# Sparse attention: VectorE puts another unit's scan between a replacement and the scan that reads it

## The diff under test

The steps of VectorE are cut anew. `first_eight` scans unit k; the mask acts on unit k - 2; `threshold` takes the second eight of unit k - 1 from its `cut`; the division keeps its lag; `without` makes `negm` and replaces the first eight of unit k. `cut` has two buffers, chosen by the parity of the sparse unit's number. A dense unit's maximum moves into `threshold`, one tick later. The other engines' programs are unchanged.

```diff
--- before.py
+++ after.py
@@ -474,7 +474,7 @@
         kc = s.sb("kc", [P, SEQ])
         vc = s.sb("vc", [P, QT, HD1])
         sb = s.sb("sb", [P, R, SEQ])
-        cut = s.sb("cut", [P, SEQ])
+        cut = s.sb("cut", [P, 2, SEQ])
         w = s.sb("w", [P, R, SEQ])
         wT = s.sb("wT", [P, RT, SEQ])
         m8 = s.sb("m8", [P, R, TOPK])
@@ -543,6 +543,9 @@
         def sparse_no(bi, r, k):
             return (bi * ROUNDS + r) * (2 * HEADS0) + k // BLKU * GROUP + k % BLKU
 
+        def order(k):
+            return (k // BLKU * GROUP + k % BLKU) % 2
+
         @b.sync
         def _(e):
             e.wait_ge(pad, 1)
@@ -731,14 +734,13 @@
             e.sem_inc(dmask, R)
             e.sem_inc(o_ok, 2)
 
-            def largest(bi, r, u, phase):
+            def first_eight(bi, r, u, phase):
+                if dense(u):
+                    return
                 n, z = unit(bi, r, u), u % R
                 e.wait_ge(copied, n + 1 + 2)
                 e.sem_inc(passed, 1)
-                if dense(u):
-                    e.reduce_max(m8[:, z, 0:1], sb[:, z, :], AX_X).then_inc(thr_ok, 1)
-                else:
-                    e.max(m8[:, z, 0:8], sb[:, z, :]).then_inc(dve, 1)
+                e.max(m8[:, z, 0:8], sb[:, z, :]).then_inc(dve, 1)
 
             def mask(bi, r, u, phase):
                 n, z = unit(bi, r, u), u % R
@@ -750,18 +752,25 @@
                     e.scalar_tensor_tensor(w[:, z, 0:CUT], sb[:, z, 0:CUT], m8[:, z, TOPK - 1:TOPK],
                                            sb[:, z, 0:CUT], ALU.is_ge, ALU.mult).then_inc(dmask, 1)
 
-            def next_largest(bi, r, u, phase):
+            def without(bi, r, u, phase):
                 if dense(u):
                     return
-                n, sn, z = unit(bi, r, u), sparse_no(bi, r, u), u % R
+                sn, z = sparse_no(bi, r, u), u % R
                 e.wait_ge(dve, 2 * sn + 1)
                 e.sem_inc(passed, 1)
-                e.match_replace(cut[:], m8[:, z, 0:8], sb[:, z, :], NEG).then_inc(dve, 1)
-
                 e.tensor_scalar(negm[:, z:z + 1], m8[:, z, 0:1], 0.0, -1.0, ALU.max, ALU.mult)
-                e.wait_ge(dve, 2 * sn + 2)
-                e.sem_inc(passed, 1)
-                e.max(m8[:, z, 8:16], cut[:]).then_inc(thr_ok, 1)
+                e.match_replace(cut[:, order(u), :], m8[:, z, 0:8], sb[:, z, :], NEG).then_inc(dve, 1)
+
+            def threshold(bi, r, u, phase):
+                n, z = unit(bi, r, u), u % R
+                if dense(u):
+                    e.wait_ge(copied, n + 1 + 2)
+                    e.sem_inc(passed, 1)
+                    e.reduce_max(m8[:, z, 0:1], sb[:, z, :], AX_X).then_inc(thr_ok, 1)
+                else:
+                    e.wait_ge(dve, 2 * sparse_no(bi, r, u) + 2)
+                    e.sem_inc(passed, 1)
+                    e.max(m8[:, z, 8:16], cut[:, order(u), :]).then_inc(thr_ok, 1)
 
             def divide(bi, r, u, phase):
                 if u % TU != TU - 1:
@@ -784,7 +793,7 @@
                     e.wait_ge(pT_free[j], pT_uses(bi, r, u, phase) + 2)
                 e.sem_inc(o_ok, 1)
 
-            long_ticks(e, BATCH, ROUNDS, U, [(0, largest), (1, mask), (9, divide), (0, next_largest)])
+            long_ticks(e, BATCH, ROUNDS, U, [(0, first_eight), (2, mask), (1, threshold), (9, divide), (0, without)])
 
         @b.gpsimd
         def _(e):
```

## The computation

```python
scores = jnp.einsum('bhqd,bhkd->bhqk', q, k) / np.sqrt(hd).astype(np.float32)
vals, idx = jax.lax.top_k(scores, FACTOR)          # FACTOR = 16
...
sparse = jnp.zeros_like(flat_scores).at[rows, idx.reshape(-1, FACTOR)].set(vals.reshape(-1, FACTOR)).reshape(scores.shape)
attn = jax.nn.softmax(sparse, axis=-1)
out = jnp.einsum('bhqk,bhkd->bhqd', attn, v)
```

## Where the time went without the edit

| what | us |
|---|---|
| time of the profiled execution | 3942.99 |
| its span | 3941.2 |
| stretch 600 to 1200: busy PE / DVE / ACT / POOL | 480.15 / 574.97 / 509.23 / 533.30 |
| stretch 600 to 1200: granted TensorE clock | 0.87 |
| one tile of 20 units, from the division at 1016.60 to that at 1089.18 | 72.58 |
| DVE scan of 128x1024 (L741, L764), replacement (L759) | 1.211, 1.228, 1.208 |
| DVE mask of 128x240 (L750) | 0.484 |
| POOL mask of 128x784, its two instructions (L804, L807) | 2.243, 1.855 |
| end of a ScalarE copy (1021.09) to the scan that reads it (1021.77), behind a division | 0.68 |
| idle time of POOL before L804, whole span | 247.3 |

### Profiler output for the unedited kernel

How to read it: one execution, slowest core, us unless ns; L and a number is a source line. 1 busy time by engine, 2 the same in 40 slices (tenths; PEclk the granted TensorE clock), 3 DMA queues, 4 the chain that set the end, 5 groups by cost and what they waited for, 6 DMA issues and landing times. The chain is left out here.

```text
span 3941.2 us, 81715 instructions
## 1 busy us (share of the span) xinstructions
PE 3124.8 (79%) x22944; PEld 2123.5 (54%) x22945; DVE 2963.3 (75%) x5345; ACT 2438.9 (62%) x4282; POOL 2523.9 (64%) x1424
## 2 busy tenths in 40 slices
PE   7838877777788787788888788866499966599899
PEld 4525544455455555455555555545477744488666
DVE  4449999999999999999999999945533346355444
ACT  2338888888888888887888888853244433122211
POOL 1249889889889888988988988856500046610131
PEclk9968888988878879887888888787699977799999
DMA  4561001141001231001231001026322256522342
GB/s 134 175 121 35 21 24 36 38 73 36 20 24 36 42 69 36 20 24 36 46 65 36 21 24 36 20 100 222 120 84 84 83 163 222 200 76 67 101 142 85
DMA packets 250779, 295.53 MB, mean 75 GB/s; under 512 B 30037, under 2 KB 216149, under 8 KB 250133
## 3 DMA queue, kind: packets, MB, share of 16 engines
q1 hardware_dynamic: 216116, 225.02, 20.1%
q0 software_dynamic: 16608, 49.04, 3.7%
q10 hardware_dynamic: 17664, 16.78, 1.3%
HBM read 144.49 MB, written 146.28 MB: 74 GB/s over the span
## 5 line engine op out<-in xcount | busy, mean ns | idle before, releaser
L804 POOL TENSOR_SCALAR at_w<-at_sb,at_m 128x784 f32<-128x784 f32 x512 | 1148.2, 2243 | 247.3 <-DVE at_m L764 218.7
L622 PE MATMUL at_pT<-ident,at_w 128*128 128x128 f32 x5120 | 844.5, 317 | 327.3 <-ACT at_wT L705 295.4
L622 PEld LDWEIGHTS at_pT<-ident,at_w 128*128 128x128 f32 x5120 | 671.0, 161 | 737.7 <-ACT at_wT L705 506.5
L807 POOL TENSOR_TENSOR at_w<-at_w,at_sb 128x784 f32<-128x784 f32 x512 | 949.6, 1855 | 42.7
L685 ACT ACTIVATE at_sb<-at_pS 128x1024 f32<-128x1024 f32 x640 | 670.4, 1048 | 346.4 <-PE at_pS L610 195.5
L705 ACT ACTIVATE at_wT<-at_pT 128x512 f32<-128x512 f32 x1280 | 707.4, 619 | 8.2 <-PE at_pT L622 7.1
L764 DVE MAX8 at_m<-at_cut 128x8 f32<-128x1024 f32 x512 | 628.8, 1228 | 46.5
L741 DVE MAX8 at_m<-at_sb 128x8 f32<-128x1024 f32 x512 | 620.2, 1211 | 49.4 <-ACT at_sb L685 29.9
L695 ACT ACTIVATE at_w<-at_w,at_negm 128x1024 f32<-128x1024 f32 x512 | 596.9, 1166 | 56.8 <-POOL at_w L807 52.2
L759 DVE MATCH_REPLACE8 at_cut<-at_m,at_sb 128x1024 f32<-128x1024 f32 x512 | 618.6, 1208 | 1.9 <-issue 1.8
L612 PE MATMUL at_pS<-at_k,at_q 96*128 96x512 bf16 x1024 | 348.1, 425 | 67.3 <-issue 37.5
(11 more groups left out here) (261 smaller groups left out, 3929.0 us busy)
## 6 DMA issues: line engine op xcount, KB each, us to landing
scr_xs<-at_zero SPq DMA_DIRECT2D x28, 1408.0 KB, 6.1
e_xb<-scr_xs SPq DMA_DIRECT2D x176, 128.0 KB, 2.1
scr_ys<-e_yb SPq DMA_DIRECT2D x176, 128.0 KB, 1.7
at_q<-scr_qP SPq DMA_DIRECT2D x96, 128.0 KB, 5.0
at_k<-scr_kP SPq DMA_DIRECT2D x96, 128.0 KB, 7.6
scr_o<-at_o ACTq DMA_DIRECT2D x64, 128.0 KB, 1.8
rt_o<-scr_o SPq DMA_DIRECT2D x16, 512.0 KB, 6.0
e_raw<-in_e_w POOLq DMA_DIRECT2D x16, 512.0 KB, 5.5
```

What stands on the lines that cost most here:

```text
L622: m = e.transpose(pT[:, j, (c % 4) * P:(c % 4 + 1) * P], w[:, u % R, c * P:(c + 1) * P], ident[:])
L804: e.tensor_scalar(w[:, z, CUT:], sb[:, z, CUT:], m8[:, z, TOPK - 1:TOPK], None, ALU.is_ge).then_inc(pmask, 1)
L807: e.tensor_tensor(w[:, z, CUT:], w[:, z, CUT:], sb[:, z, CUT:], ALU.mult).then_inc(pmask, 1)
```

## A guess before measuring

VectorE was taken to set the pace, busy 575 of 600 us. From 3943 us, 107 saved, 20 added for the late copy and 4 for GpSimd gave 3860 us, range 3835 to 3895.

## On the chip

New time over old: 1.0203, so slower.

The changed kernel takes 4022.84 us (median of 4 runs, 4019.75 to 4026.45) against 3942.94 us before (4 runs). The ratio is 1.0203, with a 95% interval of 1.0186 to 1.0221: slower by 79.9 us. I had forecast 3860 us.

A forecast was written before the change was run, and what follows sets the result against it.

The forecast's parts named there:

- The removed wait: VectorE's pause between negm's start and the next start: 87 us saved at sparse units, 20 us at dense, together 107 us.
- GpSimd, for which I had allowed 4 us: GpSimd's 66 us per tile nearly becomes the limit but stays below 69.2; 4 us added to the forecast.
- The wait of the scan behind the division: VectorE's next scan after the later division waits for a copy about 0.6 us late per tile, 20 us in all.
- a chain of division, transposes, scores and copy: Path from VectorE's later division to the copy its next scan needs, claimed to make that copy about 0.6 us late.
- The rival in the prediction: Threshold 1.5 us later, unhidden in each of 128 five-unit groups: 192 us added, 107 saved, 4028 us; chance slower 0.04.
- the ring of five buffers: Buffers that might or might not hide the threshold's delay of about 1.5 us; if not, 192 us are added.
- 0.68 us of spare time at unit 10: Slack before the change of the copy that the scan behind a division needs, used to forecast its 0.6 us lateness.

## Looking back

### Why the prediction was wrong

- **The main cause of the slowdown is that VectorE starves behind the dense units, because its new order makes each unit's mask complete 2 to 3 us later.** VectorE's idle time ahead of its first scan went from 49.4 to 158.2 us, 78.4 us of it at one place in 31 of the 32 tiles, behind dense unit 9, where there was no wait before. In the kernel before, with nothing changed but the sparse exponentials held back, in most units by 2 to 3 us, the time was 4003.3 us against 3944.2. With the dense units' scores cut in half, the changed kernel fell from 4022.8 to 3934.4 us and the kernel before only from 3944.2 to 3939.3, so the loss is gone. A dense unit's maximum also comes a tick later now; no run moved it alone, but the dense exponentials waited for nothing in either kernel (0.0 us of idle time ahead of them).
- **How it works.** The second scan of a unit used to end 4.0 to 4.2 us after the first began (5.6 at one unit of the 16 sparse ones); now it is 5.9 to 7.1 us, as another unit's first scan and a mask lie in between. GpSimd then starts up to 1.9 us after the threshold, where it was 0.4, since it is still at work on the unit before. The mask is complete 11.0 to 12.1 us after the first scan, instead of mostly 8.4 to 8.8. ScalarE waits for it at the exponential, and its next copies stand behind that. Its lead over VectorE, from the end of a copy to the start of the scan that reads it, falls at the start of a tile from 4.5 to 2.3 us. Over the next ten units, with two dense ones on which ScalarE waits for TensorE (up to 5.0 us at the second), the old kernel used up 3.8 us of lead. 4.5 us could pay that, 2.3 us cannot.
- **The removed wait was priced right.** I counted 107 us for it; between the starts of VectorE's instructions 113.8 us are gone, since negm now costs 0.055 us in the mean and not 0.07. GpSimd, for which I had allowed 4 us, did not become the limit: it idles 300.3 us ahead of its comparisons, 53 us more than before.
- **The wait of the scan behind the division was forecast at the right place, for the wrong reason and too small: 20 us forecast, 78.4 us measured there; with all other places VectorE's idle time ahead of first scans grew by 108 us.** I let the copy come 0.6 us late per tile through a chain of division, transposes, scores and copy, because the division moves one scan later. That chain did not bind: in the changed kernel the transposes began 0.7 to 2.9 us after the division's first product had ended, at all 31 places. The copy came late because its engine stands behind a mask that starts from VectorE's threshold. The step that failed is to price a reordering by the reordered engine alone and to leave out the loop through GpSimd, ScalarE and back.
- **The collisions of VectorE's mask with GpSimd's multiplication had no term in the sum.** I took VectorE's mask at its old 0.485 us. It measured 0.665 us in the mean, 92 us in all, since 114 of 512 masks now begin while GpSimd multiplies, and none did before. With a one-input instruction for that mask the changed order took 3963.9 us against 3930.2 us for the old one: 34 us of loss are left of 80, so without the collisions 46 us come back. That is less than their 92, because VectorE then waits for its copies instead (209.6 us ahead of first scans, not 158.2). The Trainium skill, "SBUF — State Buffer", section "Summary: rules for kernel authors", says that when a VectorE instruction has two SBUF inputs while a GpSimd instruction reads SBUF, the second one to issue is blocked until the first finishes. The traces agree for GpSimd's multiplication: those 114 masks took 1.10 us in the mean, and each ended only after it.
- **The rival in the prediction gave 4028 us, close to the 4022.8 measured.** It had the later threshold as the cause, but a wait of 1.5 us in each group of five units. What happened is a wait of 2.5 us (78.4 us in 31 places) about once a tile, and the collisions beside it, so it is luck that the two totals lie so near each other. I gave it a chance of 0.04 because I took the ring of five buffers as slack, and did not work out how much of the lead the dense units used up: 0.68 us of spare time at unit 10 was the number that said that almost nothing is left there.

### What to carry to other kernels

A saving on the busiest engine counts only while its inputs come early. Before a step is moved later, follow its result through the other engines back to this engine's next input, and compare the added delay with the smallest lead in the whole period, not with the mean one (here 0.7 us at one unit of twenty, and 3 to 6 us at most of the others). And when an instruction with two SBUF inputs moves in time, look at what GpSimd does at its new place.

### What the runs showed of the hardware

- VectorE's mask with two SBUF inputs does not share time with GpSimd's instruction of two inputs: of the 242 that began inside one (114 in the changed kernel, 128 with the mask at the end of the tick), each ended 0.25 to 0.37 us after the multiplication, whether it had begun 0.02 or 1.77 us into it, and took between 0.46 and 2.10 us.
- Beside GpSimd's comparison, which reads one tensor, it is held only at the beginning. In three kernels (before, changed, and with the mask at the end of the tick), 533 masks that began 0.3 to 0.7 us into the comparison ended 1.17 to 1.19 us after its start, and 758 that began later took 0.44 to 0.49 us, although the comparison ran 2.24 us. The Trainium skill, "SBUF — State Buffer", section "Summary: rules for kernel authors", has the second of two such instructions blocked until the first finishes; for the multiplication the traces agree, for the comparison they do not, and the measurement decides.
- In the other direction, in the changed kernel and the one with the mask at the end of the tick, each of the 215 comparisons on GpSimd that began while such a mask was still running took 2.39 to 2.50 us instead of 2.24.
- A VectorE instruction that reads one tensor (a replacement of eight values), 240 columns long, took 380 to 400 ns in all 512 cases, beside the multiplication too.
- A wait added ahead of ScalarE's exponential cost next to nothing where it did not outlast the lead of the copies: held back for three units of four in the kernel before it waited 47 us more (56.8 to 103.6), and the kernel took 3947.8 us against 3945.3.
